# The expert stage of a decoder layer: half-array matmuls run over the whole TensorE array

## The diff under test

Four places in `gate_up` and `down_low`. L1527 is issued over all 128 partitions in place of 64: it now also multiplies the low weights by the low half of `low_pair`, a term that was left out before. The matmuls into bank 2 write 128 rows in place of 112, the added ones from zero weights. L1540 and L1541 are issued over 128 partitions in place of 112 and 48, the added rows of weights being zero. Number and order of the instructions of every engine stay as they were; so do all waits.

```diff
             def gate_up(g, u, slot, first):
                 w, x = W[slot], xe[u % 2]
-                for n, rows in ((0, P), (1, P), (2, B2)):
+                for n in range(3):
...
                     for k in range(DK):
                         at = GU_AT + k * GUB + n * P
-                        product(pe, gu[n][0:rows, :], w[:, at:at + rows], x[:, k * CT:(k + 1) * CT], first=k == 0, last=False)
-                    at = slice(QB_AT + n * P, QB_AT + n * P + rows)
+                        product(pe, gu[n][:, :], w[:, at:at + P], x[:, k * CT:(k + 1) * CT], first=k == 0, last=False)
+                    at = slice(QB_AT + n * P, QB_AT + (n + 1) * P)
                     if n < 2:
 
-                        hi, _, cols = PAIRS[n]
+                        _, _, cols = PAIRS[n]
                         pe.wait_ge(pair_ready, 2 * count(g, u) + n + 1)
                         pe.matmul(gu[n][:, :], w.hi[:, at], low_pair[:, cols], start=False, stop=False)
-                        mm = pe.matmul(gu[n][:, :], w.lo[hi, at], low_pair[hi, cols], start=False, stop=True)
+                        mm = pe.matmul(gu[n][:, :], w.lo[:, at], low_pair[:, cols], start=False, stop=True)
                     else:
                         pe.wait_ge(low_lo, count(g, u + 1))
-                        mm = product(pe, gu[n][0:rows, :], w[:, at], low[:, :], first=False)
+                        mm = product(pe, gu[n][:, :], w[:, at], low[:, :], first=False)
                     mm.then_inc(gu_ready, 1)
 
             def down_low(g, u, slot):
...
                 qa = slice(DQ_AT + KR, DQ_AT + 2 * KR)
-                pe.matmul(dlow_bank[0:KR, :], w.hi[0:B2, qa], x.hi[0:B2, CT:2 * CT], start=False, stop=False)
-                pe.matmul(dlow_bank[0:KR, :], w.lo[KR:B2, qa], x.hi[KR:B2, CT:2 * CT], start=False, stop=True
+                pe.matmul(dlow_bank[0:KR, :], w.hi[:, qa], x.hi[:, CT:2 * CT], start=False, stop=False)
+                pe.matmul(dlow_bank[0:KR, :], w.lo[:, qa], x.hi[:, CT:2 * CT], start=False, stop=True
                           ).then_inc(dlow_ready, 1)
```

## What the kernel has to compute

```
xe   = x + w @ mask_up_W.T
gate = silu(fused(xe, gate_W, ...));  up = fused(xe, up_W, ...)      # 256 -> 176
out  = fused(gate * up, down_W, ...)                                 # 176 -> 256
fused(x, W, qa, qb, scale, w) = x @ W.T + scale * sum_k w_k * ((x @ qa_k.T) @ qb_k.T)
```

## Baseline

| | |
|---|---|
| median of 3 runs (range) | 1016.36 us (1014.90 to 1017.05) |
| span of the profiled execution | 1014.8 us |
| TensorE busy | 938.7 us, 93% of the span, 5588 matmuls |
| VectorE busy | 666.2 us, 66% |
| ScalarE busy | 518.9 us, 51% |
| GpSimd busy | 373.9 us, 37% |
| expert stage | from about 582 us to the end |

### Profiler output for the unedited kernel

The page is one execution under the profiler, slowest core; times in us unless marked ns, Lnnn a source line. Parts: engine busy times, 40 slices in busy tenths (PEclk is TensorE's granted clock), DMA queues, the critical chain, the costliest instruction groups (busy, mean ns, idle before and its releaser), DMA issues. The chain is left out here.

```text
span 1014.8 us, 15713 instructions
## 1 busy us (share of the span) xinstructions
PE 938.7 (93%) x5588; PEld 779.6 (77%) x5588; DVE 666.2 (66%) x1315; ACT 518.9 (51%) x1218; POOL 373.9 (37%) x252
## 2 busy tenths in 40 slices
PE   6899999999999997877798889999999999999993
PEld 5799999999999986756687657777777777777772
DVE  4656565555556564567578767676767776777675
ACT  4556465565556462144343365555555555555543
POOL 1622121222122120344234245555555555555431
PEclk9999999999999998899788989999999999999997
DMA  6300000000000003000100212020202020200002
GB/s 217 98 1 22 5 16 10 10 10 10 21 0 10 1 11 128 1 0 1 61 6 6 72 39 81 22 81 22 81 21 81 21 80 21 80 21 21 22 1 83
DMA packets 16428, 37.97 MB, mean 37 GB/s; under 512 B 2048, under 2 KB 6912, under 8 KB 15232
## 3 DMA queue, kind: packets, MB, share of 16 engines
q1 hardware_dynamic: 15744, 35.29, 10.5%
q0 software_dynamic: 640, 2.10, 0.6%
HBM read 34.76 MB, written 2.62 MB: 37 GB/s over the span
## 5 line engine op out<-in xcount | busy, mean ns | idle before, releaser
L234 POOL TENSOR_TENSOR att_probs<-att_probs,att_share 128x512 f32<-128x512 f32 x64 | 66.4, 1039 | 191.8 <-DVE att_share L517 191.8
L1459 POOL TENSOR_TENSOR all_xT_hi<-moe_xe,all_xT_hi 128x1024 fp32r<-128x1024 f32 x31 | 79.2, 2556 | 104.9 <-ACT all_xT_hi L1598 104.8
L1467 POOL TENSOR_TENSOR all_xT_lo<-moe_inner,all_xT_lo 128x512 fp32r<-128x512 f32 x64 | 84.5, 1321 | 88.7 <-ACT all_xT_lo L1637 86.8
L421 ACT ACTIVATE att_probs<-att_score,att_bias 128x128 f32<-128x128 f32 x256 | 90.7, 381 | 41.8 <-DVE att_bias L508 41.7
L1707 DVE TENSOR_TENSOR moe_inner<-moe_gu,moe_silu 128x512 f32<-128x512 f32 x64 | 43.9, 686 | 81.6 <-ACT moe_silu L1633 63.5
L1637 ACT ACTIVATE all_xT_lo<-moe_inner 128x512 fp32r<-128x512 f32 x64 | 40.3, 630 | 100.2 <-DVE moe_inner L1707 100.2
L554 DVE SCALAR_TENSOR_TENSOR att_OT_lo<-att_mix,att_bv,att_OT_hi 128x512 fp32r<-128x512 f32 x64 | 45.9, 750 | 58.4 <-ACT att_OT_hi L459 58.4
L459 ACT ACTIVATE att_OT_hi<-att_mix,att_bv 128x512 fp32r<-128x512 f32 x64 | 43.5, 704 | 66.1 <-PE att_mix L50 66.1
L48 PE MATMUL att_proj<-att_xT_hi,att_Wq_hi 128*128 128x256 f32 x256 | 74.8, 292 | 1.7 <-DVE att_Wq_lo L482 0.9
L48 PE MATMUL att_acc<-att_Wo_hi,att_OT_hi 128*128 128x256 f32 x256 | 73.0, 285 | 1.6 <-DVE att_OT_lo L554 1.6
L50 PE MATMUL att_proj<-att_xT_hi,att_Wq_lo 128*128 128x256 f32 x256 | 72.1, 282 | 0.0
(11 more groups left out here) (298 smaller groups left out, 2934.9 us busy)
## 6 DMA issues: line engine op xcount, KB each, us to landing
all_stage<-in_expert_w SPq DMA_DIRECT2D x8, 1152.0 KB, 5.8
moe_spread<-soft_dram SPq DMA_DIRECT2D x64, 128.0 KB
all_scale<-in_expert_scale SPq DMA_DIRECT2D x8, 320.0 KB, 6.8
att_xT<-in_xT SPq DMA_DIRECT2D x8, 256.0 KB, 3.1
att_stage<-in_Wq SPq DMA_DIRECT2D x4, 512.0 KB, 7.6
att_stage<-in_Wo SPq DMA_DIRECT2D x4, 512.0 KB, 5.6
att_x_tok<-in_x_tok POOLq DMA_DIRECT2D x8, 256.0 KB, 3.1
out<-all_r SPq DMA_DIRECT2D x4, 512.0 KB, 4.4
```

The source lines that it names most:

```text
L234: pool.tensor_tensor(p3, p3, each, ALU.mult).then_inc(prob_ready, 1)
L421: ins = act.activation(p_[:, c], score[b][:, c], ACT.Exp, bias=bias[b][:, h:h + 1], scale=SCALE, accum_out=m_[:, h:h + 1])
L1459: pool.tensor_tensor(xe[u % 2].lo[:, :], xe32[:, :], xe[u % 2].hi[:, :].bitcast(F32), ALU.subtract).then_inc(xe_lo, 1)
L1467: pool.tensor_tensor(innerT[u % 2].lo[at], inner[at], innerT[u % 2].hi[at].bitcast(F32), ALU.subtract).then_inc(inner_lo, 1)
```

## Measured

Faster: a run takes 1.7% less time than it did.

The changed kernel takes 1000.06 us (median of 4 runs, 996.39 to 1000.45) against 1016.23 before: a ratio of 0.9833, 95% interval 0.9821 to 0.9846, so about 16 us less. The forecast was 995. The profiled execution spans 998.5 us (1014.8 before).

A forecast was written before the change was run, and what follows sets the result against it. TensorE's matmul queue was taken to bound the expert stage: 35.9 us of stalls removed, less 14.6 lost at seven weight splits, gives 21.3 off the 1014.8 span, 993.5, plus 1.6 to the median: 995 us, range 979 to 1004.

The forecast's parts named there:

- The stalls belong to the number of rows and go.: TensorE around L1527 and L1541: over 128 partitions, stalls of 0.39 and 0.34 us vanish, 35.9 us in all.
- L1540 and the 112 columns cost nothing.: TensorE at L1540 and the 112-column tile: going to 128 rows or columns was taken as 0 us.
- The seven pairs keep 0.15 us of 2.24 each.: Two units at each weight split: GpSimd's L1459 delays VectorE's L1685, so L1502 waits; 2.09 us lost each, 14.6 in all.
- All 18 other units keep their whole gain.: Units outside the splits: rooms of 0.33 and 0.44 us remain before TensorE waits, so each keeps its 1.12 us.
- all of it arrives: Rival, 22%: at the splits L1685 slips in ahead of L1459, so all 35.9 us is gained: 980.5 us.
- the argument against it: At the splits: L1459 waits only for ScalarE, also 1.12 us earlier, and got ahead of L1685 by 0.29 us.
- the alternation of the two engines: At the splits: GpSimd's two instructions ahead of L1459 and VectorE's three short ones take turns, leaving L1459 ready before L1685.
- More waits: Rival, 15%: in ordinary units the 0.33 us room is used up, 25 units losing about 0.5 each: 1007 us.
- Nothing happens: Rival, 6%: stalls at L1527 and L1541 come from the PSUM bank change or the semaphore, not the rows: 1016 us.
- The clock rival: Rival, 4%: waiting some 2 us in seven places, TensorE may be granted half its clock there: 1031 us.

The follow-up runs named there:

- the single-part runs: The kernel before with only L1527, only the two down_low matmuls, or only the 112-column tile changed: 1002.50, 1011.32 and 1016.60 us.
- the columns alone: The kernel before with only the 112-column output tile widened to 128 columns: 1016.60 us, ratio 0.9999.
- The split in three: The changed kernel with GpSimd's 2304-column weight split cut into three instructions of 768, one in each of three units: 985.81 us; same edit on the kernel before: 1015.51.
- L1527 alone: The kernel before with only L1527 issued over 128 partitions: 1002.50 us, ratio 0.9859.
- `down_low` alone: The kernel before with only L1540 and L1541 issued over 128 partitions: 1011.32 us, ratio 0.9956.
- the doubled L1527: The kernel before with the 64-partition L1527 issued twice in a row: 1029.86 us, ratio 1.0143.
- the copy in three: The changed kernel with GpSimd's weight split and ScalarE's copy of new weights each cut into three pieces, and the last two units' variance moved to unit end: 982.69 us.

## Looking back

### Why the prediction was right, and what it missed

The time, 1000.06, lies in the range and 5 us over the forecast; the gain was 16.4 us by the profiled spans where 21.3 were forecast. Step by step, from the unit lengths of the two profiles:

- *The stalls belong to the number of rows and go.* Right, by the steps and by the single-part runs. Each was slightly under-sized: 0.83 and 0.37 us a unit where I had 0.78 and 0.34. The three steps around a short matmul lost what I had read (0.40 and 0.39 at the two L1527, 0.34 at L1541); the rest is in the plain steps behind them, which became a few ns shorter. The 15 ordinary units from 3 to 29 gain 18.1 us in place of 16.8, and unit 0, in which no `down_low` stands, 0.84.
- *L1540 and the 112 columns cost nothing.* Right: ratio 0.9999 for the columns alone, and the step into L1540 is 0.23 us before and after.
- *The seven pairs keep 0.15 us of 2.24 each.* Right in place and chain, and nearly in size: with 25.66 against 25.63 they keep nothing. All seven together are 0.2 us longer than before, 1.2 us short of the forecast. The split in three, worth 14 us after the change and next to nothing before, shows the cause. Three things within it were wrong or incomplete.
  - The 0.15 us was no room. In the changed kernel L1502 starts the same 0.15 us after the end of L1690 (719.88 against 719.73) although it has waited 1.50. So TensorE already waited there before the change, by about 0.1 us, which overlapping bars hide from the list of waits: the pair's second unit took 12.87 where an ordinary one took 12.77, and with the split in three it took 12.77 too.
  - GpSimd's chain did move. Its split starts 4.41 us after the pair's first matmul where before had 4.04, and behind it L1459 no longer waits for ScalarE. The two shifts cancel: L1685 comes at 14.46 where before had 14.44, and so the pair's length stays the same.
  - I put the whole wait in the pair's second unit, but the first has one too, at L1502: in the six pairs from unit 5 on, the first unit is 0.4 to 0.9 us longer than an ordinary one. In the runs with L1527 alone and with `down_low` alone it is absent, so it takes both gains to use up the room there.
- *All 18 other units keep their whole gain.* This step failed, for the last two. I sized the rooms in one ordinary unit and applied them to unit 30, where VectorE has 2 us of layernorm statistics ahead of its products, and to unit 31, where TensorE has less to do ahead of its wait. Unit 30 takes 12.58 where before had 12.29, and unit 31 to the end 32.66 where before had 31.38: 1.6 us lost in place of 2.2 gained, 3.8 of the 4.9 us that were missing. In unit 31 the wait itself only takes the gain away: the matmul behind it starts 10.70 us into the unit, where before had 10.66. The loss comes behind the wait, at half the clock (below), for which my sum had no term.
- The stage began 0.86 us later in the profiled execution after than in that of before, for which nothing in the change gives a reason.

Of the rivals, "all of it arrives" failed where the argument against it said, but not for the reason given there: L1459 got ahead of L1685 by 0.42 us, though it no longer waited for ScalarE (it starts 0.16 behind GpSimd's own L1467). L1685 was behind because VectorE's two L1682 ahead of it took 2.48 us, where before they took 2.04: the alternation of the two engines that the prediction itself describes. The rival comes near as soon as the split is cut up: 985.81 against its 980.5. "More waits" did not come in the ordinary units, which take 11.55 to 11.61. "Nothing happens" is refuted by the steps and by the doubled L1527, which shows a cost per switch of the row count and not per matmul; L1526 and L1527 write the same bank.

The clock rival was wrong for the seven pairs, with 1.00 in the row from 600 to 974. It came true in one place only, after the 2.26 us wait of unit 31: 0.57 from 976 to 980, for most of it the lower of the two levels, 1.2 of 2.4 GHz. The 256-column matmuls then follow each other at 0.21 us in place of 0.12, first in the changed kernel, then before, where the wait was 1.04 us:

```profile
976.51 0.58 PE L48 MATMUL moe_y<-moe_W_hi,all_xT_lo 112*128 112x256 f32 x1 [2.26 <-DVE all_xT_lo L1695]
976.89 0.41 PE L49 MATMUL moe_y<-moe_W_lo,all_xT_lo 112*128 112x256 f32 x1
977.10 0.41 PE L50 MATMUL moe_y<-moe_W_hi,all_xT_lo 112*128 112x256 f32 x1
```

```profile
994.11 0.39 PE L48 MATMUL moe_y<-moe_W_hi,all_xT_lo 112*128 112x256 f32 x1 [1.04 <-DVE all_xT_lo L1695]
994.34 0.28 PE L49 MATMUL moe_y<-moe_W_lo,all_xT_lo 112*128 112x256 f32 x1
994.45 0.28 PE L50 MATMUL moe_y<-moe_W_hi,all_xT_lo 112*128 112x256 f32 x1
```

Eleven such steps are about 1 us, most of the 1.3 us that unit 31 lost. How long this lasts differs from one profile to the next: behind the same wait of 2.26 us the changed kernel with the split in three keeps the slow steps until 17.2 us into the unit, the changed kernel until 13.9, and the kernel with the copy in three has none behind its 2.09 us. So the length of unit 31 (33.48, 32.66 and 32.02) says little about these edits.

### What to carry to other kernels

Read TensorE from start to start: steps of 0.32 to 0.43 us among steps of 0.23 showed a cost that a busy share of 99% hid. It was paid at the change of row count: one short matmul among full ones lost the same 0.39 us as two in a row. Before counting a gain on the busiest engine, measure at each of its waits how early the awaited work now ends, in every kind of unit, the first and last ones too. An instruction that is harmless under slack (the long split, worth next to nothing before and 14 us after) is the next thing to look for.

### What was not expected of the hardware

The stretch ahead of the expert stage, the same instructions in all kernels, ended between 586.9 and 590.2 us in the eleven profiled executions (first gate/up matmul). So the time of a single execution cannot tell a change of 3 us, and the unit lengths, alike to 0.01 us in most ordinary units, can.

Cutting one GpSimd instruction of 5.16 us over 2304 columns into three of 1.85 (0.4 us more work in all) made the changed kernel 14 us faster.
